# Self-attention and the second cross-attention as one stream, layer norm per batch, the transposed context kept, and a third of the stack's DMAs issued by ScalarE

## The edit

`attention_layer` becomes `attention_stream`, which takes a tuple of layers: cross0 alone, then self and cross1 as one stream of 16 batches. Layer norm, the transposes of `x` (`ln`, `xT`) and the values of a cross layer (`v`) become steps of the stream, one batch at a time; self's output goes back to `x` in groups of three batches (`y_out`, `y_back`), and a batch of cross1 starts its layer norm once its group is added. For self, layer norm and transposes of all batches still stand ahead of the stream, those of batch 0 and its stack first. The context is loaded and transposed once, in `prepare`. Of the 12 DMAs of a stack, ScalarE issues four. The output bias is added to `x` by GpSimd instead of by a matmul.

```diff
-        c["out_bias"] = keep(f"cross{n}_out_bias", [1, D])
-        c["ctx"] = a["ctx_1024"].rearrange("b (t p) d -> p (b t) d", p=128)
+        c["out_bias"] = keep(f"cross{n}_out_bias", [128, D])
+    chip["ctxT"] = ctxT = keep("ctxT", [128, BATCHES, SEQ])
...
+                sp.dma_start(ctx_rows[:], a["ctx_1024"].rearrange("b (t p) d -> p (b t) d", p=128)).then_inc(ctx_in, 16)
...
+                pe.wait_ge(ctx_in, 16)
+                for i in range(4):
+                    if i:
+                        pe.wait_ge(ctx_ready, i)
+                    for t in range(4):
+                        ins = nc.tensor.transpose(psX[:, 128 * t:128 * t + 128], ctx_rows[:, 4 * i + t, :], chip["ident"])
+                    ins.then_inc(ctx_full, 1)
...
-def attention_layer(nc, chip, layer):
-    causal = layer != "cross0"
-    own_kv = layer == "self"
-    w = chip[layer]
-    STEPS = BATCHES
-    AHEAD, BEHIND = 4, 1
+def attention_stream(nc, chip, layers):
+    name0 = layers[0]
+    causal = name0 != "cross0"
+    STEPS = BATCHES * len(layers)
+    BEHIND = 2
...
     fill = {step: [] for step in range(NU)}
...
+    if causal:
+        fill[0] += [("mid", 3), ("stack", 3), ("v", 1), ("v_rows", 1)]
+        fill[1] += [("norm1", -1), ("y_back", -1)]
+        fill[2] += [("parts", 1), ("oT", -1), ("y_out", -1), ("ln", 4)]
+        fill[3] += [("rows", 1), ("xT", 4), ("reorder", 3)]
+        fill[4] += [("norm0", 0), ("proj", 4)]
+        fill[5] += [("y", -1), ("hi", 4), ("v_order", 2)]
     else:
...
+        fill[0] += [("mid", 3), ("stack", 3), ("v", 1)]
+        fill[1] += [("norm1", -1)]
+        fill[2] += [("oT", -1)]
+        fill[3] += [("parts", 1), ("y", -1), ("ln", 4)]
+        fill[4] += [("rows", 1), ("xT", 4)]
+        fill[5] += [("norm0", 0)]
+        fill[6] += [("proj", 4)]
+        fill[7] += [("hi", 4)]
...
+    if own(0):
+        first = [("ln", 0), ("xT", 0), ("proj", 0), ("hi", 0), ("mid", 0), ("stack", 0)]
+        for g in range(1, BATCHES):
+            first += [("ln", g), ("xT", g)]
+            if g == 2:
+                first += [("proj", 1), ("hi", 1)]
+        first += [("v_all", n) for n in range(4)] + [("v_spread", 0), ("mid", 1), ("stack", 1)]
...
+        for what, g in first:
+            do(what, 0 if what != "v_all" else g, g if what != "v_all" else 0)
+        for j in range(-4, STEPS + BEHIND):
+            for (what, n), ahead in order:
+                g = j + ahead
+                if what == "y_back":
+                    g -= 1
+                if 0 <= g < STEPS and not skipped(what, g):
...
-                            for a in range(2):
+                        sp.wait_ge(hi_ready, 2 * g + 2)
+                        for i_th, i in enumerate((2, 5, 1, 4, 0, 3)):
+                            if i_th == 1:
+                                sp.wait_ge(mid_ready, 2 * g + 2)
+                            if i_th == 4:
+                                sp.wait_ge(lo_ready, 2 * g + 2)
+                            for a in range(2 if i_th >= 4 else 1):
                                 at = 64 * a + 8 * i
-                                src = part[:, s % 2, i, a, :, :] if own_kv else part[a:128:2, s % 2, i, :, :]
+                                src = part[:, g % 2, i, SEQ * a:SEQ * a + SEQ] if own(g) else part[a:128:2, g % 2, i, :]
                                 sp.dma_start(to[at:at + 8, rows], src).then_inc(stack_in[b], 16)
...
+                    elif what == "y_out" and (g % Y_GROUP == Y_GROUP - 1 or g == BATCHES - 1):
+                        group, nb = y_group(g)
+                        sp.wait_ge(oT_ready, g + 1)
+                        if group >= 1:
+                            sp.wait_ge(yT_ready, group)
+                        for h in range(HEADS):
+                            sp.dma_start(y_raw[:, h, 0:nb, :], oT_own[8 * h:8 * h + 8, group % 2, :, 0:nb, :]).then_inc(y_in, 16)
...
+                    if what == "ln":
+                        pool.wait_ge(stats_ready, g + 1)
+                        if g >= 2:
+                            pool.wait_ge(xn_ready, g - 1)
+                        pool.tensor_tensor(rstd[:, g % 2, :], var_eps[:, g % 2, :], chip["minus_half"][:, 0:2], ALU.pow)\
+                            .then_inc(rstd_ready, 1)
+                        pool.wait_ge(rstd_ready, g + 1)
+                    elif what == "xT" and not own(g):
+                        pool.wait_ge(xn_ready, g + 1)
+                        s = g % BATCHES
+                        tok = x[:, 2 * s:2 * s + 2, :]
+                        pool.tensor_tensor(tok, tok, w["out_bias"][:, :].unsqueeze(1).broadcast_to([128, 2, D]), ALU.add)\
+                            .then_inc(x_biased, 1)
...
+                    if what == "xT":
+                        act.wait_ge(xT_full, nth["xT", g] + 1)
+                        act.activation(xT[:, s, :], banks("xT", g, 0)[:, 0, 0:SEQ], ACT.Copy).then_inc(xT_ready, 1)
...
+                    elif what == "stack":
+                        if own(g):
+                            if g == 0:
+                                act.wait_ge(raw_set, 2)
+                            if g >= 2:
+                                act.wait_ge(reordered, g - 1)
+                            to, rows = raw, g % 2
+                        else:
+                            if g >= NB:
+                                act.wait_ge(exp_full, (g - NB + 1) * NU)
+                            to, rows = stack, g % NB
+                        act.wait_ge(mid_ready, 2 * g + 2)
+                        for i in (2, 5, 1, 4):
+                            src = part[:, b, i, SEQ:2 * SEQ] if own(g) else part[1:128:2, b, i, :]
+                            act.dma_start(to[64 + 8 * i:64 + 8 * i + 8, rows], src).then_inc(stack_in[g % NB], 16)
...
+                    elif what == "y_back":
+                        group, nb = y_group(g)
+                        act.wait_ge(y_in, 16 * HEADS * (group + 1))
+                        if group >= 1:
+                            act.wait_ge(y_full, group)
+                        act.activation(yT[:, 0:nb, :].rearrange("p b (h r) -> p b h r", h=HEADS),
+                                       y_raw[:, :, 0:nb, :].rearrange("p h b r -> p b h r"), ACT.Copy).then_inc(yT_ready, 1)
...
+                    if what == "ln":
+                        if g >= BATCHES:
+                            group = s // Y_GROUP
+                            dve.wait_ge(y_added, group + 1)
+                        for t in range(2):
+                            ins = dve.bn_stats(stats[:, b, t, :], x[:, 2 * s + t, :])
+                        ins.then_inc(aggr_chain, 1)
+                        dve.wait_ge(aggr_chain, 2 * g + 1)
+                        for t in range(2):
+                            ins = dve.bn_aggr(mean_var[:, b, t, :], stats[:, b, t, :])
+                        ins.then_inc(aggr_chain, 1)
+                        dve.wait_ge(aggr_chain, 2 * g + 2)
+                        dve.tensor_scalar(var_eps[:, b, :], mean_var[:, b, :, 1], LN_EPS, None, ALU.add).then_inc(stats_ready, 1)
+                    elif what == "xT":
+                        if g >= 2:
+                            dve.wait_ge(xT_full, nth["xT", g - 2] + 1)
+                        dve.wait_ge(rstd_ready, g + 1)
+                        for t in range(2):
+                            ins = dve.tensor_scalar(xn[:, b, t, :], x[:, 2 * s + t, :], mean_var[:, b, t, 0:1], rstd[:, b, t:t + 1],
+                                                    ALU.subtract, ALU.mult)
                         ins.then_inc(xn_ready, 1)
...
+                    elif what == "v":
+                        dve.wait_ge(misc_full, use_of["v", g] + 1)
+                        dve.wait_ge(probs_free, max(g - 1, 0) * NU)
+                        dve.tensor_tensor(values[:, b, :, :, 0:8], misc[:, 0:SEQ].rearrange("p (k h e) -> p k h e", k=2, h=HEADS),
+                                          w["v_bias"][:, :].rearrange("p (h e) -> p h e", h=HEADS).unsqueeze(1)
+                                          .broadcast_to([128, 2, HEADS, DK]), ALU.add).then_inc(misc_free, 1)
...
+                    elif what == "y_back":
+                        group, nb = y_group(g)
+                        dve.wait_ge(y_full, group + 1)
+                        t0, nt = 2 * Y_GROUP * group, 2 * nb
+                        tok = x[:, t0:t0 + nt, :].rearrange("p t (j e) -> p t e j", j=16)
+                        dve.tensor_tensor(tok, tok, pairs[pair_of["y_back", g, 0]][:, 0:128 * nt].rearrange("p (t e j) -> p t e j", t=nt, e=DK),
+                                          ALU.add).then_inc(y_added, 1)
...
+                    if what == "xT":
+                        pe.wait_ge(xn_ready, g + 1)
+                        wait_pair(pe, ("xT", g, 0))
+                        out = banks("xT", g, 0)
+                        nc.tensor.transpose(out[:, 0, 0:128], xn[:, g % 2, 0, :], ident[:])
```

(125 more changed lines are left out.)

450 lines of the change are left out of this document (185 added, 265 removed).

## What the kernel has to compute

```python
x = x + _L0_attn_ref(_layernorm(x), ...)                       # segment attention
x = x + _L0_xattn_ref(_layernorm(x), ctx_1024, ctx_1024, ...)  # cross0
x = x + _L0_ffn_ref(_layernorm(x), ...)                        # eight experts
x = x + _L1_attn_ref(_layernorm(x), qkv_kernel, qkv_bias)      # self
x = x + _L1_xattn_ref(_layernorm(x), ctx_1024, ctx_1024, ...)  # cross1
x = x + _L1_ffn_ref(_layernorm(x), ...)                        # ternary

def attention(query, key, value):          # 16 heads of 8, per batch
    Q, K, V = heads(query @ Wq), heads(key @ Wk), heads(value @ Wv)
    Q, K = Q * cos + rotate_half(Q) * sin, K * cos + rotate_half(K) * sin   # cross layers alone
    p = softmax(where(mask, Q @ K.T * scale, -inf))
    return (p @ V) @ Wo + bo               # self: no Wo, its heads are cut from (heads, tokens, 24)
```

## Where the time went without the edit

| what | before |
| --- | --- |
| median of 3 runs | 1410.82 us (1409.73 to 1416.02) |
| profiled execution: its own time, span | 1415.49 us, 1413.7 us |
| busy, share of the span: TensorE, VectorE, ScalarE, GpSimd | 75%, 55%, 49%, 26% |
| first row maximum of cross0, of self | 392.2 us, 889.5 us |
| last piece of self's output copied from PSUM starts | 1061.24 us |
| first scores of cross1 start | 1120.93 us |
| last row maximum of cross1 | 1258.6 us |

### Profiler output for the unedited kernel

One profiled execution on the slowest core, in us unless ns is written; L12 is line 12 of the kernel. 1 busy time (PEld: TensorE's weight loads), 2 busy tenths in 40 slices (PEclk: granted clock), 3 DMA queues, 4 the chain that ended last, 5 costly groups with the idle time before them and its releaser, 6 DMA issues. The chain is left out here.

```text
span 1413.7 us, 23979 instructions
## 1 busy us (share of the span) xinstructions
PE 1060.0 (75%) x8597; PEld 646.1 (46%) x8657; DVE 783.7 (55%) x1920; ACT 686.4 (49%) x1436; POOL 374.1 (26%) x461
## 2 busy tenths in 40 slices
PE   2389999996479999549999983288784478883764
PEld 2157776675334444226666651134333234441333
DVE  6556666663266654466666652266534355544575
ACT  1146666664225555347887753156451245441221
POOL 0367777771221110231121223111000322101000
PEclk9979999998679999769999996589897689997877
DMA  3400000000141210120000001643302332200001
GB/s 98 76 2 2 1 0 0 0 2 28 26 62 30 47 25 3 60 61 0 0 0 0 0 1 21 74 49 48 40 3 45 45 58 42 42 3 1 0 0 30
DMA packets 50357, 36.19 MB, mean 26 GB/s; under 512 B 10409, under 2 KB 47200, under 8 KB 50144
## 3 DMA queue, kind: packets, MB, share of 16 engines
q1 hardware_dynamic: 49184, 34.79, 15.0%
q10 hardware_dynamic: 1088, 0.26, 0.1%
HBM read 12.43 MB, written 1.05 MB: 10 GB/s over the span
## 5 line engine op out<-in xcount | busy, mean ns | idle before, releaser
L1143 DVE TENSOR_REDUCE cross_peak<-cross_scores 128x4 f32<-128x1024 f32 (+1 forms) x112 | 136.1, 1223 | 109.7 <-PE cross_scores L1255 68.7
L1058 ACT ACTIVATE cross_probs<-cross_scores 128x1024 f32<-128x1024 f32 x112 | 114.6, 1024 | 138.0 <-PE cross_scores L1289 69.0
L1645 DVE TENSOR_TENSOR moe_h_low<-moe_h,moe_h_high 128x512 fp32r<-128x512 f32 x128 | 88.2, 689 | 75.6 <-ACT moe_h_high L1633 75.1
L556 ACT ACTIVATE seg_probs<-seg_scores,seg_neg_peak 128x80 f32<-128x80 f32 x256 | 80.5, 327 | 81.5 <-DVE seg_neg_peak L617 81.5
L508 POOL TENSOR_TENSOR seg_swapped<-seg_swapped,table 128x256 f32<-128x256 f32 x128 | 100.1, 782 | 66.3 <-DVE seg_swapped L614 66.3
L1630 ACT ACTIVATE moe_h<-moe_h,b 128x512 f32<-128x512 f32 x128 | 84.7, 662 | 38.2 <-PE moe_h L1677 33.1
L662 PE MATMUL seg_proj<-seg_xs,seg_w_qkv 128*128 128x256 f32 x256 | 90.0, 439 | 6.3 <-ACT seg_xs L540 4.9
L1633 ACT ACTIVATE moe_h_high<-moe_h 128x512 fp32r<-128x512 f32 x128 | 76.7, 599 | 4.0
L1143 DVE TENSOR_REDUCE self_peak<-self_scores 128x4 f32<-128x1024 f32 (+1 forms) x48 | 58.5, 1223 | 33.5 <-PE self_scores L1258 32.6
L1058 ACT ACTIVATE self_probs<-self_scores 128x1024 f32<-128x1024 f32 x48 | 49.1, 1023 | 54.9 <-PE self_scores L1289 54.9
L977 POOL TENSOR_TENSOR cross_full<-cross_term 128x256 f32<-128x256 f32 x32 | 22.6, 727 | 200.9 <-DVE cross_term L1121 200.9
(11 more groups left out here) (390 smaller groups left out, 2511.2 us busy)
## 6 DMA issues: line engine op xcount, KB each, us to landing
stack<-cross_part SPq DMA_DIRECT2D x192, 64.0 KB
self_raw<-self_part SPq DMA_DIRECT2D x96, 64.0 KB
moe_raw<-in_L_ffn_W SPq DMA_DIRECT2D x16, 256.0 KB, 3.1
seg_w_qkv<-in_L_attn_W_qkv SPq DMA_DIRECT2D x1, 1536.0 KB
self_v_raw<-self_vT SPq DMA_DIRECT2D x16, 64.0 KB
out<-x SPq DMA_DIRECT2D x1, 1024.0 KB
self_y_raw<-self_oT SPq DMA_DIRECT2D x24, 32.0 KB
table<-in_table SPq DMA_DIRECT2D x1, 609.0 KB
```

The source lines that it names most:

```text
L556: ins = act.activation(probs[:, r, i, :], scores[n % 2][:, A_KEYS * i:A_KEYS * i + A_KEYS], ACT.Exp, bias=neg_peak[:, r, i:i + 1], accum_o ...
L1058: act.activation(probs[:, u % RING, :], pairs[pair_of["exp", s, n]][:], ACT.Exp, scale=score_scale)\
L1143: dve.reduce_max(to, heads, AX.X).then_inc(max_free, 1)
L1645: dve.tensor_tensor(h_part[1][:, s % RING, :], h_ps[s % RING][:], h_part[0][:, s % RING, :], ALU.subtract).then_inc(h_low, 1)
```

## Measured

Change in run time: +1.9%.

The kernel after took 1440.2 us (median of 4 runs, 1436.89 to 1446.85) against 1413.4 us before (4 runs): 1.019 times the time before, 95% interval 1.014 to 1.025. It became 26.8 us slower. The profiled execution's span is 1437.7 us, against 1413.7.

The account below looks back on a forecast made before the run. Between its stages the kernel was taken as bound by chains, not by TensorE. Gains of 65 + 16 + 25 less costs of 31 (over 24 batches) and 3 gave 72 us: 1410.8 to 1339 us, range 1300 to 1382.

Parts of the forecast that it names:

- the price of ScalarE's issues: All 24 batches: ScalarE's issues, 3.3 us a batch, cost 0.7 us, a fifth of their length, the rest in idle time.
- a way to a slower kernel: All 24 batches: issues and buffer waits delay each 3.3 us, added turns 2; 127 us lost, 1435 us; slower: 0.03.
- The passage from self to cross1: Between self's last drain and cross1's first scores: one stream saves 59.7 us, plus 5 for the thin pipeline behind.
- The start of self: Self's first stacks: batch 0's norm first saves about 12 us, ScalarE taking four of twelve issues more; 16 in all.
- The start of cross0: Cross0's start, TensorE idle there: no context load and one batch's norm save 25 us.
- The stream's own price: All 24 batches: transposes, value products and pair turns now in the stream cost 0.6 us a batch.
- The preparation: Before the layers: the context's load and transposes, moved there, cost 3 us.

## Looking back

### Why the prediction was wrong

Forecast were 1339 us, 72 us less than before; measured were 1440.2, 26.8 more. The main cause of the measured outcome is the block of four DMA issues on ScalarE: with all issues back on SyncE the kernel took 1384.9 us, 55.3 less and below the time before. Added alone to the kernel before, the same issues cost 42.4 us.

- **The step that failed: the price of ScalarE's issues.** The prediction took 0.7 us a batch, a fifth of their length, since ScalarE is idle half of the time: 17 us in all. Putting the issues back on SyncE gave 55.3. In a batch of cross0 before, ScalarE's longest idle piece was 2.65 us (first row below) and the next 1.96, so a block of 2.96 us fits into none. In the changed stream the block stands behind a group of activations that an exponential follows without a gap, as the rows of the kernel with SyncE issuing all show (second and third); ScalarE's one longer idle piece, 3.42 us, lies elsewhere in the batch. So an exponential is late by the whole block:

```profile
456.68 1.02 ACT L1058 ACTIVATE cross_probs<-cross_scores 128x1024 f32<-128x1024 f32 x1 [2.65 <-PE cross_scores L1286]
...
459.02 1.15 ACT L1097 ACTIVATE cross_part<-cross_rest 128x512 bf16<-128x512 f32 x2
460.06 1.02 ACT L1114 ACTIVATE cross_probs<-cross_scores 128x1024 f32<-128x1024 f32 x1
```

- In cross0 the block made a batch 5.3 us longer, more than its own length: 3.8 us as idle time of TensorE, and 1.4 us because TensorE came back at the lower of its two levels, 1.2 GHz, and did part of its matmuls at that (granted clock 0.89 to 0.94 over a batch instead of 1.00, busy time 23.2 us instead of 21.8). In the joined stream it was 2.1 us a batch, over the first twelve. How much a block costs hangs on where it stands: added to the kernel before, it cost 2.9 us a batch in cross0, about 5 in cross1 and next to nothing in self (seven intervals of 120.5 us in sum against 119.5).
- The prediction named a way to a slower kernel, 1435 us, at a chance of 0.03: ScalarE's issues and its waits for stack buffers delay every batch by their full 3.3 us, and the stream adds 2. The issues were indeed the main cause. That its time lies near the measured one is partly luck: only 17 of the 24 batches have their stack issued between other batches, the waits for buffers cost nothing (each block began within 0.1 us of the activation before it), and the stream's price was smaller.
- Not the transfers: three activations of 2.95 us in the place of the issues, with all DMAs issued by SyncE, cost 40.9 us. Not the occupied time as such: the same four issues spread over four units cost 14.7 us where the block, in an otherwise like kernel, cost 62.9. (Spreading them makes the pieces shorter and also moves three of them to other places in the batch; which of the two counts was not told apart.) Some 14 us between issues and activations stay open.
- **The passage from self to cross1: held.** Forecast were 65 us gone by letting cross1 start under self's last batches. From the first output copy of self's last batch to that of cross1's first lay 97.6 us before and 23.1 us after, 74.5 us less. (The prediction also reads 15.6 us for a batch of self: from the first to the last of its 16 copies lie 15 half batches, so it is 16.6. Nothing in its sum rests on it.)
- **The start of self: missed.** Forecast were 16 us won by normalizing batch 0 first and letting ScalarE take four of the twelve issues. From the stage's first layer norm to its first output copy it took 90.0 us before and 108.5 after. ScalarE's share had the wrong sign: back on SyncE it was 99.6 us, and the issues alone, added to the kernel before, made it 95.1. For the rest two things stand in the trace, read there and not tried apart. The norms of eight batches run one behind another through VectorE, GpSimd, TensorE and ScalarE, 2.4 us each where nothing interferes, and end at 903.7 us, 37.5 us into the stage; for all 16 tiles in bulk that took 14.4 us. The 16 transfers of the values start behind them, 45.2 us into the stage instead of 33.1, and stand in SyncE's queue ahead of the second stack. The first two rows are of the kernel before, where self starts at 846.31 us, the others of the changed kernel, where it starts at 866.20:

```profile
856.47 4.19 DVE L1108 TENSOR_SCALAR self_xn<-x,self_mean_var,self_rstd 128x128 f32<-128x128 f32 x16 [3.10 <-POOL self_rstd L969]
...
879.37 13.13 SPq L946 DMA_DIRECT2D self_v_raw<-self_vT  x16
...
903.13 0.60 DVE L1182 TENSOR_SCALAR self_xn<-x,self_mean_var,self_rstd 128x128 f32<-128x128 f32 x2 [0.94 <-POOL self_rstd L1022]
...
911.38 13.70 SPq L993 DMA_DIRECT2D self_v_raw<-self_vT  x16
...
925.12 19.37 SPq L989 DMA_DIRECT2D self_raw<-self_part  x16
...
945.62 1.43 DVE L1208 COPY stack<-self_raw 112x1024 bf16<-112x1024 bf16 x4 [32.86 <-DMA self_raw<-self_part]
```

- So VectorE can reorder the second stack only 79.4 us after the start of self's layer norm, where it was 64.9 us before the change.
- **The start of cross0: right in kind, too large.** Forecast were 25 us won, with no context to load and one batch's norm in place of all; it was 8.0 (80.7 to 72.7 us up to the first output copy), and 13.9 with SyncE issuing all.
- **Not seen at all: the reorder.** The change moved the issue of self's stacks to half a batch before VectorE reorders them; before it was more than a batch. VectorE then waits for transfers and holds back the maxima. With the reorder moved four units of scores later (a batch of self has six) and SyncE issuing all, the kernel took 1364.4 us instead of 1384.9: 20.5 us. With ScalarE's block kept, the same move made 1427.3 of 1440.2: 12.9 us.
- **The stream's own price: about right in cross0, far off in self.** Forecast were 0.6 us a batch. With all issues on SyncE it was 1.7 us between the first batches of cross0 (23.95 against 22.3 us), and 0.6 over all seven intervals (148.0 against 143.8). Self's seven intervals took 119.5 us before, 171.7 after, 161.0 with SyncE issuing all, and with the reorder later too still 146.0. The 26.5 us that remain were not tried apart. The nearest thing in that trace is TensorE's waits for self's maxima, 28.5 us in all; in the longest, 8.62 us, SyncE issued the 16 transfers of self's output ahead of them. The preparation, with the context in it, grew by 4.0 us where 3 were forecast.

Together: 38 us too little for the block (55.3 - 17), 26 for the start of self (16 + 9.6), 11 for that of cross0 (25 - 13.9) and 20.5 for the reorder make 96 of the 99 us (72 + 26.8) between forecast and result. That they add up so closely is luck: the sum leaves out that the passage gave 9.5 us more than forecast, and the 26.5 us of self's batches on the other side. The Trainium skill, page "DMA: Bandwidth & Descriptors", section "Issuing engines are not separate DMA queues", says that issuing from several engines saves only the sequencer's time, as all transfers run on the same 16 DMA engines. In these runs there was nothing to save by it: with ScalarE issuing four of the twelve, spread, the kernel took 1379.1 us, with SyncE issuing all 1364.4. On which DMA engines the transfers ran no run here tells apart.

### What to carry to other kernels

Before handing work to an engine that is half idle, look at how its idle time is cut and what stands right behind the place where the work goes: here the longest idle piece of a batch was 2.65 us, and a block of 3 us ahead of an exponential cost 5.3 us a batch in cross0, the same issues one by one about a quarter of what the block cost. Price a stop of the engine that feeds TensorE at its length plus what TensorE may lose in clock behind it. That is its price where TensorE has to wait for it; in self of the kernel before it was nearly free, and what made it so was not tried apart. When steps of a pipeline are moved, write down for each transfer how many units lie between its issue and its reader, and what else its queue issues in between.

The Trainium skill, page "Perfetto Trace Analysis", section "DMA Optimizations", says that if generating the descriptors is the bottleneck, balancing DMAs over the sync, scalar and GPSIMD engines may help. Here, with ScalarE in the path of the exponentials, the block of issues cost 55.3 us, and the measurement decides.

### What the runs showed of the hardware

- ScalarE was held 2.96 us by four DMA issues of 64 KB, as long as by three activations of 128 x 1024 (2.95 us), and TensorE waited alike behind both (3.39 and 3.13 us).
- After an idle stretch of 3.39 us, and in the other kernel of 3.13 us, TensorE's pairs of 512-column bf16 matmuls took 1.04 to 1.06 us instead of 0.59 to 0.61. It was not so each time: behind a stretch of 3.11 us, one batch later, the granted clock stayed at 1.00. After a stretch of 1.06 us the four 256-column matmuls behind it kept their 0.39 us.
- Two small DMAs of maxima were issued at 1000.60 us, behind 16 others whose issuing took SyncE 10.3 us, and TensorE waited 8.62 us for them. From 990 to 1001 us the DMA engines were busy 0.54 of the time: it was SyncE's queue that held the two back.
